# Attention and mixture-of-experts blocks on one core: softmax maxima moved within SBUF by SyncE, the last batch's expert sums by 0/1 matmuls, and a fixed timetable for each batch's stages

## What was changed

Three things change. The maxima go from `mT` into the three rows of `qop` by two transfers within SBUF, issued by SyncE in its own order; the copy in DRAM and GpSimd's three issues per step are gone. The stages behind a batch's last step are put at fixed units (`timed_routing`), with distances between statistics, normalisation, turn and logits, and the stages from the experts of layer 0 to the operands of layer 1 each move by one or two units. For batch 3 in layer 1, `take` makes an 80 x 512 matrix of 0 and 1 per expert, and `rejoin` multiplies it on TensorE with the expert's rows, four matmuls per expert, into one PSUM bank that `hold_x` has filled with x; the scatter to DRAM, the read back and the two additions are gone for this batch, and the additions and stores of batches 0 to 2 come ahead of the last `rejoin`.

```diff
--- before.py
+++ after.py
...
-        scr_m = nc.dram_tensor("scr_m", (B, NG, 48, P), BF16, kind="Internal").ap()
...
+        takes = pw[0:CAPACITY, 0:NE,:]
+        iota_t = pw[0:CAPACITY, NE,:]
...
+            def max_rows(L, s):
+
+                b, g = divmod(s, NG)
+                sp.wait_ge(m_copied, L * STEPS + s + 1)
+                for par in range(2):
+                    row = par * HALF + MAX_ROW
+                    sp.dma_start(qop[row:row + 3, b % 2, 2 * g:2 * g + 2,:].rearrange("p j (i q) -> p (j i) q", i=NI),
+                                 mT[24 * par:24 * (par + 1), s % 2,:]).then_inc(m_in[g], 16)
+
...
-            def max_turn(L, s):
-
-                b, g = divmod(s, NG)
-                gs = L * STEPS + s
-                pool.wait_ge(m_copied, gs + 1)
-                pool.dma_start(scr_m[b, g], mT[:, s % 2,:]).then_inc(m_out[g], 16)
-
-            def max_rows(L, s):
-
-                b, g = divmod(s, NG)
-                pool.wait_ge(m_out[g], 16 * (L * B + b + 1))
-                src = scr_m[b, g].rearrange("(r part k) q -> r part k q", r=2, part=3)
-                for par in range(2):
-                    row = par * HALF + MAX_ROW
-                    pool.dma_start(qop[row:row + 3, b % 2, 2 * g:2 * g + 2,:].rearrange("p j (i q) -> p (j i) q", i=NI),
-                                   src[par]).then_inc(m_in[g], 16)
 
...
-                    act.wait_ge(m_out[gp % NG], 16 * (gp // NG + 1))
+                    act.wait_ge(m_in[gp % NG], 32 * (gp // NG + 1))
...
+            def hold_x():
+
+                pe.wait_ge(x_done, RESIDUAL[1, 0, LAST] + 1)
+                pe.wait_ge(pv_copied, LAYERS * STEPS)
+                mm(pvb[:], ident[:], x[:, LAST * NI:,:].rearrange("p i c -> p (i c)"), start=True, stop=False)
+
+            def rejoin(e):
+
+                n = SENT * NE + e
+                pe.wait_ge(takes_ready, e + 1)
+                pe.wait_ge(y_ready, y_ops(n + 1))
+                for i in range(NI):
+                    last = mm(pvb[:, i * C:(i + 1) * C], takes[:, e, i * P:(i + 1) * P], y_rows[n % Y_BUFFERS][:, 0:C],
+                              start=False, stop=(e == NE - 1 and i == NI - 1))
+                last.then_inc(rejoined, 1)
+
...
                 if n >= Y_BUFFERS:
-                    v.wait_ge(homed[n % Y_BUFFERS], homes(n - Y_BUFFERS))
+                    before_it = n - Y_BUFFERS
+                    if before_it < SENT * NE:
+                        v.wait_ge(homed[n % Y_BUFFERS], homes(before_it))
+                    else:
+                        v.wait_ge(rejoined, before_it - SENT * NE + 1)
+                if g == SENT:
+                    V.scalar_tensor_tensor(out=y_rows[n % Y_BUFFERS][:, 0:C], in0=u[0:CAPACITY, 0, 0:C],
+                                           scalar=slot_w[:, e, LAST:LAST + 1], in1=gates[0:CAPACITY, B + LAST, 1,:],
+                                           op0=ALU.mult, op1=ALU.mult).then_inc(y_ready, 1)
+                    return
...
+            def token_row():
+                v.wait_ge(pv_done, LAYERS * STEPS)
+                V.scalar_tensor_tensor(out=iota_t.rearrange("p (a n) -> p a n", a=NE), scalar=float(T // NE),
+                                       in0=iota8[0:CAPACITY].unsqueeze(2).to_broadcast([CAPACITY, NE, T // NE]),
+                                       in1=iota_s[0:CAPACITY, 0:T // NE].unsqueeze(1).to_broadcast([CAPACITY, NE, T // NE]),
+                                       op0=ALU.mult, op1=ALU.add).then_inc(last_slots, 1)
+
+            def last_tokens():
+
+                v.wait_ge(slot_w_ready, B)
+                V.tensor_scalar(home_f[:], fetched[:,:, TOKEN2], 0.5, float(-LAST * T), ALU.mult, ALU.add).then_inc(last_slots, 1)
+
+            def take(e):
+
+                v.wait_ge(last_slots, 2)
+                V.tensor_scalar(takes[:, e,:], iota_t, home_f[:, e:e + 1], None, ALU.is_equal).then_inc(takes_ready, 1)
+
             def finish(b):
                 xb = x[:, tiles_of(b),:]
+                if b == LAST:
+                    v.wait_ge(rejoined, NE)
+                    v.wait_ge(x_done, RESIDUAL[1, 1, b])
+                    V.tensor_copy(xb.rearrange("p i c -> p (i c)"), pvb[:]).then_inc(x_done, 1)
+                    return
                 v.wait_ge(back_in[b], 16)
                 v.wait_ge(x_done, RESIDUAL[1, 1, b])
...
+def timed_routing(more, done, L, b):
+
+    after = dict(out_turn=0, project=0, stat=1, norm=3, turn=4, logits=5, route_exp=6, route=7, gates=8, place0=9, position=9)
+    for name, *at in (stage for stage in routing_stages(L, b) if stage != SPACE):
+        spread(more, done + after[name], done + after[name] + 1, [(name, *at)])
 
 
...
         done = behind(b * NG + NG - 1) + UNITS + 2
-        spread(more, done, done + 9, routing_stages(0, b))
+        timed_routing(more, done, 0, b)
         spread(more, done + 10, done + 16, by_tokens("scatter0", b))
         spread(more, done + 16, done + 17, [("rest_weights", b, j) for j in range(W_RING)] + [("fetch0", b, 0)])
-        spread_groups(more, done + 23, done + 35, first_experts(b))
-        spread(more, done + 36, done + 41, by_tokens("gather0", b))
-        spread(more, done + 44, done + 55, [("combine0", b)] + norm_stages(1, 0, b) + input_stages(1, b))
+        spread_groups(more, done + 23, done + 34, first_experts(b))
+        spread(more, done + 34, done + 39, by_tokens("gather0", b))
+        spread(more, done + 42, done + 43, [("combine0", b), ("stat", 1, 0, b)])
+        spread(more, done + 44, done + 45, [("norm", 1, 0, b)])
+        spread(more, done + 46, done + 54, [("turn", 1, 0, b)] + input_stages(1, b))
     for L in range(LAYERS):
         for b in range(B):
             if L * B + b < 2:
                 continue
             loaded = 14 if b == 2 else 36
             if L == 1:
-                loaded = behind(b * NG + NG - 1) + UNITS + 2 + 55
+                loaded = behind(b * NG + NG - 1) + UNITS + 2 + 54
             for g in range(NG):
                 at = max(loaded + g // 2, behind(L * STEPS + (b - 2) * NG + g) + UNITS - 1)
                 spread(more, at, at + 1, [("operands", L, b, g)])
     end = behind(STEPS - 1) + UNITS + 2 + 36
     spread(more, end, end + 1, [("early_experts",)])
 
-    every = [(g, e) for g in range(len(GROUPS)) for e in range(NE)]
-    experts = [[("expert_hidden", *every[0])]]
-    for n in range(len(every) + 1):
-        experts.append(([("expert_hidden", *every[n + 1])] if n + 1 < len(every) and every[n + 1] != (1, 0) else []) +
-                       ([("expert_out", *every[n])] if n < len(every) else []) +
-                       ([("expert_turn", *every[n - 1]), ("expert_home", *every[n - 1])] if n else []))
+    def hidden(n):
+        return [("expert_hidden", *divmod(n, NE))]
+
+    def outputs(n):
+        return [("expert_out", *divmod(n, NE))]
+
+    def sent(n):
+        return [("expert_turn", *divmod(n, NE)), ("expert_home", *divmod(n, NE))]
+
+    def kept(e):
+        return [("expert_turn", SENT, e), ("take", e)]
+
     for b in range(B - 1):
         done = behind(STEPS + b * NG + NG - 1) + UNITS + 2
-        spread(more, done, done + 9, routing_stages(1, b))
+        timed_routing(more, done, 1, b)
         spread(more, done + 10, done + 14, by_tokens("scatter", b))
         spread(more, done + 16, done + 17, [("fetch", b)])
         if b < B - 2:
@@ -1761,13 +1827,23 @@
     out += flatten(more[unit] for unit in sorted(more))
 
     three = [stage for stage in routing_stages(1, B - 1) if stage != SPACE]
-    out += three[:4] + [("dispatch", B - 2, 0), ("dispatch", B - 2, 1), ("slot_weights", B - 2)] + three[4:5] + experts[0] + three[5:6] + \
-        experts[1] + three[6:9] + [("expert_turn", *every[0]), ("expert_home", *every[0])] + three[9:] + \
-        by_tokens("scatter", B - 1) + [("fetch", B - 1)] + experts[2][:2] + flatten(experts[3:NE + 1])
-    out += [("dispatch", B - 1, 0), ("dispatch", B - 1, 1), ("slot_weights", B - 1), ("expert_hidden", 1, 0)]
-    out += flatten(experts[NE + 1:NE + 2]) + [("bring", 0)] + flatten(experts[NE + 2:])
-    out += [stage for b in GROUPS[0] for stage in (("finish", b), ("store", b))] + [("bring", 1)]
-    return [stage for stage in out + [("finish", B - 1), ("store", B - 1)] if stage != SPACE]
+    out += three[:4] + [("dispatch", B - 2, 0), ("dispatch", B - 2, 1), ("slot_weights", B - 2)] + three[4:5] + hidden(0) + \
+        three[5:6] + hidden(1) + outputs(0) + three[6:9] + sent(0) + three[9:] + by_tokens("scatter", B - 1) + \
+        [("fetch", B - 1), ("token_row",)] + hidden(2) + outputs(1)
+    begun = 2
+    ahead = 0
+    for n in range(begun, SENT * NE + 1):
+        if n == SENT * NE - ahead:
+            out += [("dispatch", LAST, 0), ("dispatch", LAST, 1), ("hold_x",), ("slot_weights", LAST), ("last_tokens",)]
+        out += (hidden(n + 1) if n + 1 < SENT * NE else []) + (outputs(n) if n < SENT * NE else []) + sent(n - 1)
+    out += hidden(SENT * NE)
```

(30 more changed lines are left out.)

## The computation

```python
x = x + ga * attention_0(layernorm(x) * (1 + ca) + sa)        # latent K/V, rotary positions
x = x + gb * experts_0(layernorm(x) * (1 + cb) + sb)          # top 2 of 8, hidden 256
x = x + ga * attention_1(layernorm(x) * (1 + ca) + sa)        # low-rank additions, no rotation
h = layernorm(x) * (1 + cb) + sb
probs = softmax(h @ Wr); p, e = top_k(probs, 2)
pos = rank of (token, choice) among those of the same expert; keep = pos < 80
buf[e, b, pos] = h * keep
y = relu(buf @ W1 + b1) @ W2 + b2                             # hidden 512
x = x + gb * sum over the two choices of y[e, b, pos] * keep * p

# attention, for all heads
scores = q @ k.T / sqrt(8), masked to the lower triangle
out = softmax(scores) @ v
```

## The kernel as it stood

| what | value |
|---|---|
| time, median of 3 runs | 670.09 us (669.05 to 670.68) |
| the profiled execution, its own time | 671.1 us |
| its span in the trace | 668.9 us, 14974 instructions |
| PE busy (TensorE matmul) | 516.6 us, 77% |
| PEld busy (TensorE weight load, beside PE) | 332.2 us, 50% |
| DVE (VectorE) / ACT (ScalarE) / POOL (GpSimd) busy | 408.7 / 320.0 / 228.4 us |
| chain that ended last, by engine | PE 44%, DVE 18%, DMA 17%, issue 8%, POOL 7%, ACT 4% |
| 600 to 625 us (experts, batches 0 to 2) | PE busy 25.00, PEld 21.79, granted clock 0.93 |
| 625 to 655 us (experts, batch 3) | PE busy 28.71, PEld 27.99, granted clock 0.56 |
| 655 to 669 us (the end) | PE busy 0.26, DVE 6.22, granted clock 0.50 |

### One profiled run, no edit

How to read it: one execution, slowest core, us unless ns; L and a number is a source line. 1 busy time by engine, 2 the same in 40 slices (tenths; PEclk the granted TensorE clock), 3 DMA queues, 4 the chain that set the end, 5 groups by cost and what they waited for, 6 DMA issues and landing times.

```text
span 668.9 us, 14974 instructions
## 1 busy us (share of the span) xinstructions
PE 516.6 (77%) x5665; PEld 332.2 (50%) x5665; DVE 408.7 (61%) x1158; ACT 320.0 (48%) x690; POOL 228.4 (34%) x291
## 2 busy tenths in 40 slices
PE   3775996878879997975687589967868878589991
PEld 2443554334446654653564256633434344268891
DVE  4677785687777676435966465687677762231314
ACT  1211564445467675750376357644545646235540
POOL 5003220112431365054235421154521621407752
PEclk9655798888799998995899789987898997779755
DMA  7464246773731442177235622662241100501133
GB/s 210 109 173 134 65 127 175 180 173 95 231 124 47 110 122 72 55 203 210 67 103 163 188 66 64 170 173 72 56 122 52 45 3 10 148 8 42 41 118 103
DMA packets 86983, 74.04 MB, mean 111 GB/s; under 512 B 10176, under 2 KB 79219, under 8 KB 86900
## 3 DMA queue, kind: packets, MB, share of 16 engines
q1 hardware_dynamic: 79744, 65.65, 35.4%
q0 software_dynamic: 7168, 7.44, 4.0%
HBM read 45.86 MB, written 30.79 MB: 115 GB/s over the span
## 4 chain that ended last, share of the span: by engine, by line
PE 44%; DVE 18%; DMA 17%; issue 8%; POOL 7%; ACT 4%; SPq 1%; POOLq 0%; DVEq 0%; ACTq 0%
PE pvb L983 8%; DMA scr_m<-mT 7%; DMA qop<-scr_m 5%; PE bank L1108 4%; PE bank L1116 4%; PE bank L959 4%; PE pair L1081 3%; PE bank L1070 3%; PE pair L930 3%; DMA kop<-scr_k 2%; PE pair L993 2%; DVE routed L1223 2%; POOL slot_rows L526 2%; PE bank L855 2%; DVE negmax L1307 2%
## 5 line engine op out<-in xcount | busy, mean ns | idle before, releaser
L687 ACT ACTIVATE pw<-bank 128x512 f32<-128x512 f32 x320 | 173.9, 598 | 103.6 <-PE bank L965 100.5
L983 PE MATMUL pvb<-pw,vaug 128*32 128x512 f32 (+3 forms) x1024 | 110.1, 507 | 3.1 <-ACT oT L709 2.7
L959 PE MATMUL bank<-qop,kop 55*128 55x384 bf16 (+3 forms) x512 | 74.6, 324 | 44.6 <-DMA qop<-scr_m 35.4
L1307 DVE TENSOR_REDUCE negmax<-pair 128x2 f32<-128x1024 f32 x64 | 78.2, 1222 | 46.5 <-PE pair L936 46.5
L930 PE MATMUL pair<-kop,qop 55*128 55x384 bf16 (+3 forms) x512 | 77.1, 335 | 33.1 <-DMA kop<-scr_k 20.4
L1309 DVE TENSOR_REDUCE negmax<-pair 128x2 f32<-128x768 f32 x64 | 61.3, 957 | 35.2 <-PE pair L936 33.9
L959 PEld LDWEIGHTS bank<-qop,kop 55*128 55x128 bf16 x512 | 25.8, 95 | 83.6 <-DMA qop<-scr_m 37.8
L588 POOL DMA_DIRECT2D scr_m<-mT x32 | 19.1, 598 | 127.9 <-ACT mT L697 127.9
L597 POOL DMA_DIRECT2D qop<-scr_m x64 | 34.1, 538 | 80.7 <-DMA scr_m<-mT 80.7
L936 PEld LDWEIGHTS pair<-bits,wide 64*128 64x128 bf16 x1024 | 49.2, 104 | 18.0 <-issue 8.5
L965 PEld LDWEIGHTS bank<-bits,wide 64*128 64x128 bf16 x1024 | 47.7, 101 | 15.5 <-issue 5.4
(11 more groups left out here) (219 smaller groups left out, 993.1 us busy)
## 6 DMA issues: line engine op xcount, KB each, us to landing
shared<-rest_rows SPq DMA_DIRECT2D x28, 321.0 KB
qop<-scr_q SPq DMA_DIRECT2D x64, 102.0 KB
scr_q<-parts SPq DMA_DIRECT2D x48, 128.0 KB, 2.9
scr_k<-parts SPq DMA_DIRECT2D x48, 128.0 KB, 2.4
kop<-scr_k SPq DMA_DIRECT2D x64, 96.0 KB
token_rows<-blank SPq DMA_DIRECT2D x1, 2048.0 KB
arrived<-slot_rows SPq DMA_DIRECT2D x4, 512.0 KB, 6.3
y_rows<-latent SPq DMA_DIRECT2D x16, 128.0 KB, 2.0
```

The costliest lines, as they stand in the source:

```text
L687: nc.scalar.activation(pw[:, (s % 2) * ST_UNITS + 2 * k + v,:], src[:], ACT.Exp, scale=SCALE)\
L959: mm(dst[v][:, c0:c0 + n], kop[rows, b % 2, 2 * g + pr, j * P:(j + 1) * P], qop[rows, b % 2, 2 * g + pr, j * P:T], start=True, stop=False)
L983: last = mm(pvb[32 * h:32 * h + 32, j * P:T], vaug[:, b * NI + j, col:col + 32], pw[:, (s % 2) * ST_UNITS + slot, c0:c0 + T - j * P], star ...
L1307: V.tensor_reduce(nm[:,:, pr, 3], u[:], AX, ALU.max, negate=True).then_inc(reduced, 1)
```

## Expected

The prediction took TensorE as idling behind other engines in attention and as the limit at the end. It summed 670 - 20 (maxima) - 6 (timetable) + 7 (longer end) = 651 us, with a range of 638 to 665 us.

## Timing with the edit

The kernel now needs 3.1% less time.

The changed kernel takes 648.06 us (median of 4 executions, 645.45 to 653.23) beside 670.38 us for the kernel before; the ratio is 0.9693, with a 95% interval of 0.9649 to 0.9737. The profiled execution is the one of 653.23 us, with a span of 651.4 us, so 17.5 us of the difference can be followed in the two traces. It is the slowest of the four.

What follows compares the result with a forecast made beforehand.

Steps and rivals of the forecast that it cites:

- 26 us from attention: Attention, where TensorE idles behind other engines: 20 us back from waits for maxima, 6 us from waits for normalised rows.
- a loss of 7 us at the end: End, batch 3's expert pass with TensorE as limit: added products outweigh the read back saved, 7 us longer.
- The end's own items: End: rejoin 11 to 13 us for eight experts, product holding x 1 us, against 5 us saved on last rows.
- the 32 products of rejoin: Batch 3's expert pass: four more products per expert, 1.4 to 1.7 us each expert, 11 to 13 us for eight.
- The last rows: Kernel's end: a 0.7 us copy replaces batch 3's read of 3.89 us, its issue and two additions; saves 5 us.
- moving the softmax maxima within SBUF: Attention: one hop and GpSimd's place in the path fall away; some 20 of TensorE's 35.4 us waits come back.
- the way to the slower side: Attention: SyncE reaches maxima transfers late, attention gives nothing back, longer end stays: 677 us; slower by over 0.3%: chance 0.09.
- The timetable: Attention: distance between normalisation, turn and logits, for which TensorE waits 21.0 us; 6 us of that counted as gain.

## Review

### Why the sum came out and its terms did not

The forecast was 651 us with a range of 638 to 665 us, and 648.06 us was measured, a ratio of 0.9693. The direction held. The terms behind it were 26 us from attention and a loss of 7 us at the end. (The end's own items, 11 to 13 us for rejoin, 1 us for the product that holds x, less 5 us, add up to 7 to 9 us.) In the two traces attention gave 6.5 us and the end gained 11.0 us. By the medians the new end alone is worth about 7 us (ratio 0.9898), which leaves about 15 of the 22 us for attention. On either account attention gave less than forecast and the end gained where a loss was forecast: two errors cancelled, and that the sum came within 3 us of the measurement is luck.

**The end was priced at the wrong clock.** The step was that the 32 products of rejoin, the 0/1 matmuls that add each expert's rows of batch 3 into one bank, cost 11 to 13 us, by what products took in the kernel before at a granted clock of 0.50. That price is nearly right at that clock: 32 such products added to the kernel before, with nothing else changed, took 1.71 to 1.79 us per expert, 14 us in all, and three of its four executions took 682.78 to 689.76 us. But in the changed kernel the whole pass over batch 3 ran at 1.00, 2.4 GHz. Four products of a layer of an expert took 0.89 to 1.05 us instead of 1.63 to 1.71 us, rejoin's four 0.89 us, and the pass became 4.0 us shorter with more work in it. The new end alone, with attention as before, took 659.8 us, ratio 0.9898.

**What held the clock.** Not the added work: with 32 products added to the kernel before and nothing taken away, the last pass, the one over batch 3, ran at 0.50. Not the width of the products either: the old pass, with its products of 80 columns, ran at 1.00 in two kernels, the one with the timetable alone and the one in which a product that serves nothing fills an idle stretch ahead of the pass. That stretch is the best candidate. In the kernel before, TensorE was idle for 0.99 us while ScalarE copied the dispatched rows, and from 629 us on the clock was at 0.50 (TensorE's record with its start, its length and the idle time before it; then one microsecond: busy us of TensorE, weight load, VectorE, ScalarE and GpSimd, granted clock, DMA share, GB/s):

```profile
626.41 2.68 PE L1108 MATMUL bank<-shared,w 128*128 128x80 f32 x16 [0.99 <-issue]
...
629.00:630.00 1.00, 1.00 (x7) 1.00 (x6) 0.00 (x0) 0.33 (x1) 0.69 (x2) 0.50 0.15 41
```

In the changed kernel the product that puts x into the bank and a turn stand there. The five kernels without that pause ran their last pass at 1.00 in the profiled execution. Of the six with it, four ran at 0.50, the one with the timetable alone at 1.00, and with the pause put into the changed kernel the fall came only after a second pause of 1.27 us. Each of these is a single traced execution, so the pause is likely to bring the lower clock, but this is not proved, and what decides whether it does is open. What the clock is worth is better known: in the changed kernel with the pause put back, at 0.50 from 622 us on, the stretch behind attention took 93.9 us instead of 83.4 us.

**A clock gained is not all time gained.** Filling the pause in the kernel before gave a ratio of only 0.9925. The chain of its end went over GpSimd, which scatters each expert's rows to DRAM. In the changed kernel batch 3's rows do not go that way, so that its chain is back on TensorE from 636 us on. Before that, from 615 us on, it still runs over the scatters of batches 0 to 2 (start, length, what):

```profile
618.89 2.14 DMA token_rows<-rot,home
...
623.77 0.91 POOL token_rows L585
...
633.50 2.13 DMA token_rows<-rot,home
```

TensorE was idle for 0.33 to 0.48 us ahead of four of rejoin's groups, and the clock stayed at 1.00.

**The last rows.** The step was that batch 3 no longer waits to be read back, 5 us. From the last turn to the end the trace shows 8.8 us instead of 13.6 us, 4.9 us less. The mechanism and the size were right.

**The maxima: right about the hop, wrong about what is left of it.** The step was that moving the softmax maxima within SBUF, one hop instead of two through DRAM, brings back 20 us of the 35.4 us that TensorE waited for them. In the changed kernel it waits 46.3 us. The transfers stand in SyncE's order behind its loads: in one place 24 loads are issued from 432 to 454 us, seven of them at about 2 us each, while maxima whose copy began at 442.11 us wait until 454.54 us, and TensorE is idle for 11.5 us. The forecast had named this as the way to the slower side and given it too little weight. With the transfers within SBUF as the only change the kernel took 674.45 us (ratio 1.0117) when SyncE issued them and 632.23 us (0.9464) when GpSimd did; the changed kernel with GpSimd as issuer took 625.86 us (0.9327). The hop was thus worth more than the 20 us forecast, some 36 us alone, and the choice of the engine took it back. It did so by the time of issue: at the loads of the same batch GpSimd issued 3.1 us after the copy's start and SyncE 12.4 us, while the flight took 6.28 us from GpSimd and 5.27 us from SyncE. SyncE also stood still for 78.8 us, in 13 waits, until the maxima that it had to send were copied, which held up the loads behind them; its share is not separated.

The Trainium skill, "Trainium Kernel Development and Optimization", section Key Constraints, says that transfers issued from different engines run on the same 16 DMA engines, and that several issuers only save the sequencer's issue time. The flights of 6.28 and 5.27 us do not contradict it. But with the maxima as the only change the choice of the issuer, and with it the place among that engine's other instructions, was worth 42 us. Its page "DMA: Bandwidth & Descriptors", section Issuing engine by pattern, puts simple loads and stores on Sync and calls issue by SyncE or ScalarE generally faster. For these two small transfers the measurement decides otherwise, because SyncE's order was full around them.

**The timetable.** I counted 6 us. Alone it gave a ratio of 0.9878, some 8 to 11 us, and TensorE's wait for normalised rows went from 21.0 to 11.2 us. The mechanism was right and the size too small. In its traced execution, the fastest of four, 7.3 us came from attention and 5.6 us from the end, whose last pass ran at the upper clock there; the interval of the ratio, 0.9798 to 0.9958, allows 3 to 14 us.

**The main cause of the outcome**, 22 us less, is that three parts each bring about 1%: the new end alone has the ratio 0.9898, mainly by the upper clock in its last pass and the read back that is gone; the timetable alone has 0.9878; and, with both in place, moving the maxima takes the ratio from 0.9812 to 0.9693. Why the maxima by SyncE lose alone (1.0117) and gain with the others is not settled. TensorE's long waits for them are in both kernels, 42.8 and 46.3 us, and with the maxima put back in the changed kernel they are shorter, 38.3 us; what is smaller with the maxima within SBUF is TensorE's busy time in attention, 397.0 us instead of 404.8 us at a mean granted clock of 0.88 in both, for a reason that no run shows. Single traces do not settle it either: with one and the same attention, two kernels' profiled executions differed by 8 us at the last copy of the product with v (568.05 and 560.28 us).

### What to carry to other kernels

Before moving a small, urgent transfer to another engine's queue, list what that engine issues in order around it: a hop saved can be worth nothing behind 24 bulk loads. Price added products at both of TensorE's clocks, give the forecast for each, and look at the granted clock behind pauses of about 1 us ahead of a long dense stretch; in this kernel's end the two levels were 10 us apart. Before splitting a gain by two traces, see how far two executions with the same instructions differ. When one engine is made faster, look at once for the engine that runs beside it at nearly the same pace, here GpSimd with its scatters.

### What the runs showed of the hardware

A load issued by SyncE took 0.25 to 0.39 us in its sequencer at first (432 to 434.4 us in the changed kernel) and 1.9 to 2.1 us from the fifth operand pair on, for the loads into `kop`, while those into `qop` between them stayed at 0.25 to 0.48 us. In the changed kernel with GpSimd as issuer of the maxima the same loads into `kop` took 1.59 to 2.13 us. Time of issue is thus no constant: late in such a burst SyncE was held up on every second load. A transfer of 6 KB within SBUF, issued by GpSimd, landed after 2.2 us in the median and after 6.6 us at most; beside this burst it flew for 6.28 us.

The granted clock fell from 1.00 to 0.50 behind pauses of TensorE of 1.0 to 1.3 us in a stretch where it was otherwise busy almost without a gap, and then stayed at 0.50 for over 20 us of uninterrupted busy time (630 to 655 us in the kernel before, 622 to 644 us in the changed kernel with the pause put back). Idle stretches of 0.33 to 0.48 us in the changed kernel's last pass left it at 1.00. A pause of 0.99 us was not always followed by the fall: it was not with the timetable alone. The Trainium skill, "TensorE: Matmul & The Clock Gate", section What's actually happening, says that the number of matmuls which one and the same kernel runs at the lower clock at its start differs from run to run. The mean granted clocks of the four executions with the pause put back, 0.844 to 0.863, are compatible with such a variation in the middle of a kernel; only one of them has a trace, so no run here shows it.
